# A dense expert unit after every third group of gathered tiles, both its layers ahead of the next pair's turning, and three additions a unit

## The chip, the cores and the metric

The kernel runs on one core of a Trainium2 chip. The metric is device microseconds of one execution, the median of three runs. A profile is one further execution; its rows count from the core's first instruction.

## The reference

2 x 1024 rows of 256 features are layer-normed and go through two branches whose product is added to the input. One branch is a projection with rotation, tanh, group norm and a transposition of each batch. The other is a feed-forward layer: a shared expert and 32 routed ones, six for each row.

```python
xn = _layernorm(x)
s = group_norm_rows(tanh(relu(rope_rotate(xn @ W_Q)) + hh_b)); s = swapaxes(s, -2, -1).reshape(B, T, C)
idx, w = _route(xn, Wr, br)                      # 6 of 32 experts a row, 4 of 8 groups of experts
def step(acc, ew):                               # over the 32 experts
    w1, w2, g = ew
    return acc + g[:, None] * (square(relu(xn @ w1.T)) @ w2.T), None
ffn = square(relu(xn @ Ws1.T)) @ Ws2.T + acc
out = x + s * silu(ffn)
```

## The kernel before

The 2048 rows are 16 tiles of 128. Five tiles are computed **densely**: each of the 32 experts is applied to all of their rows, with a gate per row. The other eleven are **routed**: a table in HBM (`xtab`) holds their rows, a list of 97 tiles of 128 slots sorted by expert says which row goes to which slot, and GpSimd (POOL) gathers each tile of slots with one indirect DMA (L614). A tile's results go back to a table `ytab`; at the end POOL gathers six results for every routed row (66 gathers, L623) and VectorE (DVE) adds them up, weighted (L1264).

All work of the feed-forward layer is a list of 74 **units**, `UNITS`, written out by `units()`. A unit is one expert on a block of dense rows ("dense"), half the shared expert ("shared"), or a group of four gathered tiles ("slots", 25 of them). Before: 8 early units, 10 dense ones (`LEAD`), the 25 slot groups (units 18 to 42, `LAST` = 42), and the remaining 31 dense units (43 to 73). Every engine has its own queue and walks the same list with a loop over k; it does in step k what the code places there, in that order, and waits on semaphores. What a step holds:

- **TensorE (PE)**, step k of the slot groups: `turn_slots(k + 1, 1)` transposes the second pair of tiles of the next group (L913, name `rot`); `first(k)`, the first layer of group k (L937 to L939, name `hp`; L949 to L951 for a dense unit); `second_slots(k - 2, 0)`, the second layer of the first pair of group k - 2 (L960, `rot`); `turn_slots(k + 2, 0)`; `second_slots(k - 2, 1)`. The second layer of a dense unit is `second_dense` (L988, name `dp`).
- The turned pairs and the second layers' results go in turn through three banks of PSUM (`rot`), so each writes only after the copy out of the third use before it: `turn_slots(k + 1, 1)` waits for the DVE's copy of `second_slots(k - 3, 0)`.
- **DVE**, step k: `relu(k)` (L1247 for a slot group, L1245 with the gate for a dense unit), then `leave_slots(k - 2, h)`, the copies out of the banks (L1257), then work of the other branch and, in the last stage, the additions of `adds_by(k)` (L1264) and `finish`.
- **ScalarE (ACT)**, step k: the copy of the turned second pair, the square of unit k (L680), the copy of the turned first pair (L694), every second group's second copy out (L709).
- **POOL**: gather a waits until tile a - 8 is turned (`t_done`), since its ring has eight places. The 66 final gathers wait until all of `ytab` is stored, and each until the addition five before it is done.
- Sixteen places elsewhere in the list are fixed by unit numbers: eight projections of the other branch (`queries`, L1002 to L1005) every third unit from 17 on, eight transpositions (`turn_branch`, L1017) every second unit from 41 on. `ADDS = (12, 5)` places 12 additions on 5 units, from unit `LAST` + 4 = 46 on; the last of the 66 stand at unit 73.

Of the kernel before, what the change touches and what calls it, by code (L numbers as in the profile page):

```python
# [48 lines left out]
GROUPS = (TILES + J - 1) // J  # L49
# [17 lines left out]
OHRING = 4  # L67
GRING = 3
LEAD = 10
ADDS = (12, 5)  # L70

W_SCALE = 64.0
WQ_SCALE = 256.0
# [10 lines left out]
def units():  # L84


    early = [("dense", BLOCKS[0], u) for u in range(NS)]
    early += [("shared", c, u) for c in ROUTED_CHUNKS for u in range(NS)]
    dense = [("dense", BLOCKS[0], u) for u in range(NS, N)]
    dense += [("dense", c, u) for c in BLOCKS[1:] for u in experts_at(c)]  # L90
    slots = [("slots", g, 0) for g in range(GROUPS)]
    return early + dense[:LEAD] + slots + dense[LEAD:], len(early)


def build(nc, x, w1, w2, wr, br, wq, hh_b, gn, cos, sin, consts, out, xtab, ytab, gtab):
    with ExitStack() as ctx:
# [209 lines left out]
        UNITS, EARLY = units()  # L306
        NU = len(UNITS)
# [11 lines left out]
        leaves = {}  # L319
# [25 lines left out]
        FIRST_SLOTS = EARLY + LEAD  # L345
# [15 lines left out]
        LAST = unit_at[("slots", GROUPS - 1, 0)]  # L361
# [48 lines left out]
        leaving = lambda k: [i for i in (k - 2, k - 1) if i in leaves and UNITS[i][0] == "slots" and left_at(i) == k]  # L410
# [217 lines left out]
        def _(act):  # L628
# [54 lines left out]
            def rows_hot(i):  # L683
                act.wait_ge(one_made, i + 1)
                nc.scalar.activation(one_a[:, i % OHRING], one_a[:, i % OHRING], ACT.Copy,
                                     scale=row_id[:, ROUTED[i]:ROUTED[i] + 1]).then_inc(one_ready, 1)

            def copy_slots(k, h):
                own = leaves[k][h]
                act.wait_ge(t_done, own[-1] + 1)  # L690
                if own[0] >= TRING:
                    act.wait_ge(l1_done, unit_at[("slots", (own[0] - TRING) // J, 0)] + 1)
                at = own[0] % TRING
                nc.scalar.activation(xt[:, at:at + len(own), :, :, :].rearrange("p a k h r -> p (a k) h r"),  # L694
                                     halves(bank_of["turn", k, h])[:, 0:len(own) * KC, :, :], ACT.Copy)\
                  .then_inc(xt_copied, len(own))
# [83 lines left out]
            for k in range(EARLY, END):  # L780
                if k + 1 < NU and UNITS[k + 1][0] == "slots" and len(leaves[k + 1]) > 1:
                    copy_slots(k + 1, 1)
                if k == LAST + 1:
                    for i in leaving(k):
                        if exit_by_act(i, 1):
                            leave_slots(i, 1)
                if 0 <= k - HOT_AT < len(HOT_PAIRS):
                    for i in HOT_PAIRS[k - HOT_AT]:
                        rows_hot(i)
                if k < NU:  # L790
                    square(k)
                if k + 2 < NU and UNITS[k + 2][0] == "slots":
                    copy_slots(k + 2, 0)
                leave_shared_of(k - 2)
                for b in range(1, len(BLOCKS)):
                    if k == GATES_AT[b]:
                        copy_gates(b)
                for s in HIGH_W.get(k, ()):
                    high_w(s)
                if k != LAST + 1:  # L800
                    for i in leaving(k):
                        if exit_by_act(i, 1):
                            leave_slots(i, 1)
                for p in pairs_at(k, BIAS_AT):
                    act.wait_ge(hpre_ready, p + 1)
                    nc.scalar.activation(hh, hpre, ACT.Tanh, scale=1.0 / WQ_SCALE).then_inc(hh_ready, 1)
                for p in pairs_at(k, MEAN_AT):
                    act.wait_ge(hd_ready, p + 1)
                    nc.scalar.activation(hh, hd_of(p), ACT.Square).then_inc(hsq_ready, 1)
                for p in pairs_at(k, SM_AT):  # L810
                    act.wait_ge(st_ready, p + 1)
                    for ch in range(KC):
                        op = nc.scalar.activation(turns_of(p // 2, ch)[:, :, 2 * (p % 2):2 * (p % 2) + 2],
                                                  bp[:, ch, :].rearrange("p (jj r) -> p r jj", jj=2), ACT.Identity,
                                                  scale=gn_sb[:, ch:ch + 1], bias=gn_sb[:, 2 + ch:3 + ch])
                    op.then_inc(sm_ready, 1)
                for c in BLOCKS:
                    if k == last_of[c] + 3:
                        leave_sum(c)
                for j in finishing(k):  # L820
                    silu_sum(j)

        @block.tensor
        def _(pe):
# [206 lines left out]
            for k in range(2, NU + 2):  # L1031
                if k == 3:
                    turn_chunk(NCH - 1)
                if k == 4:
                    pe.wait_ge(consts_ready, 2)
                    count_before(1)
                for b in range(len(BLOCKS)):
                    if k == GATES_AT[b]:
                        turn_gates(b)
                if k == 5:  # L1040
                    count_before(2)
                if k == COUNT_AT:
                    count_before(3)
                    count()
                if 0 <= k - PLACE_AT < len(HOT_PAIRS):
                    place(HOT_PAIRS[k - PLACE_AT])
                if k + 1 < NU and UNITS[k + 1][0] == "slots" and len(leaves[k + 1]) > 1:
                    turn_slots(k + 1, 1)
                if 2 <= k < NU and k != LAST + 1:
                    first(k)  # L1050
                if k == COUNT_AT:
                    bases()
                kind = UNITS[k - 2][0]
                if kind == "dense":
                    second_dense(k - 2)
                if kind == "shared" and k - 2 in leaves:
                    second_shared(k - 2)
                if k == COUNT_AT:
                    experts()
                for i in leaving(k):  # L1060
                    if i != LAST:
                        second_slots(i, 0)
                if k + 2 < NU and UNITS[k + 2][0] == "slots":
                    turn_slots(k + 2, 0)
                for i in leaving(k):
                    for h in range(i != LAST, len(leaves[i])):
                        second_slots(i, h)
                if k == LAST + 1:
                    first(k)
                for p in pairs_at(k, Q_AT):  # L1070
                    queries(p)
                for p in pairs_at(k, TURN_AT):
                    turn_branch(p)

        @block.vector
        def _(dve):
# [281 lines left out]
              .then_inc(wqlo_ready, 1)  # L1358

            for k in range(HOT_AT + len(HOT_PAIRS), END):  # L1360
                if k < NU and k != LAST + 1:
                    relu(k)
                for i in leaving(k):
                    for h in range(len(leaves[i])):
                        if not exit_by_act(i, h):
                            leave_slots(i, h)
                if k == LAST + 1:
                    relu(k)
                for s in range(POOL_STEPS, WSTEPS):
                    if k == PLACED - 1 + (s - POOL_STEPS) // 2:  # L1370
                        low_w(s)
                for c in range(2, NCH):
                    if k == WEIGH_AT(c):
                        weigh(c)
                for i in range(0, NR, 2):
                    if k == WK_AT(i):
                        slot_gates(i)
                for p in pairs_at(k, ROT_AT):
                    rotate(p)
                for p in pairs_at(k, BIAS_AT):  # L1380
                    add_bias(p)
                for p in pairs_at(k, MEAN_AT):
                    group_mean(p)
                for h in range(PAIRS // HALF):
                    if k == ROOT_AT(h):
                        group_root(0)
                    if 0 <= k - ROOT_AT(h) < NEWTON:
                        group_root(k - ROOT_AT(h) + 1)

                for p in pairs_at(k, VAR_AT):  # L1390
                    group_var(p)
                for p in pairs_at(k, NORM_AT):
                    group_norm(p)
                for n in range(adds_by(k - 1), adds_by(k)):
                    add(n)
                for j in finishing(k - 1):
                    finish(j)
# [49 lines left out]
```

## Time and profile before

| | |
|---|---|
| median of 3 runs | 379.11 us (378.57 to 380.47) |
| the profiled execution's own time | 378.85 us |
| its span, first to last instruction | 377.0 us |
| PE busy | 314.3 us, 83% of the span |
| DVE busy | 224.9 us, 60% |
| POOL busy | 204.7 us, 54% |
| mean granted TensorE clock | 0.958 |

1.85 us of the execution's own time lie outside the span. Busy times are sums over the span; the rows below take it apart by stage. The ends of matmuls are modelled by the profiler.

### The profile page before, as it was taken

To read this page: it belongs to the slowest core of one execution; us is meant where nothing else is said; L and a number is where in the kernel's file an instruction comes from. 1 tells how busy PE (TensorE), PEld (TensorE's weight loads), DVE (VectorE), ACT (ScalarE), POOL (GpSimd) and SP (SyncE) were. 2 spreads that over 40 slices of the span, in tenths; PEclk is the share of its full clock that TensorE was granted. 3 is DMA by queue.
4 is the path that set the end of the run, shared out by engine and by line. 5 is a ranking of instruction groups with operands and counts; after the bars stand their busy time and mean duration, and the time that the engine had idled before them with its cause. 6 is when DMAs were issued, how large, how long until landed. Compare 5 with 4: busy or idle time off the path is not lost.

```text
span 377.0 us, 6927 instructions
## 1 busy us (share of the span) xinstructions
PE 314.3 (83%) x2224; PEld 235.7 (63%) x2224; DVE 224.9 (60%) x585; ACT 178.1 (47%) x293; POOL 204.7 (54%) x226
## 2 busy tenths in 40 slices
PE   0679866999959779897989797999999989774995
PEld 0445644777747667675767575785777666553984
DVE  4758739796303385647467736577765666544466
ACT  3887796673514445445544545553352331212123
POOL 1956633803765666666565666202676667674450
PEclk9999899699998989999999999999999999995899
DMA  8266449313542446565656565446698656564352
GB/s 302 114 207 211 152 165 343 108 56 97 172 126 65 147 144 193 150 186 158 184 160 178 159 177 161 141 166 184 182 317 252 173 153 194 147 174 141 105 145 88
DMA packets 39651, 62.92 MB, mean 167 GB/s; under 512 B 5282, under 2 KB 25538, under 8 KB 39618
## 3 DMA queue, kind: packets, MB, share of 16 engines
q1 hardware_dynamic: 31794, 41.11, 33.2%
q0 software_dynamic: 7824, 21.38, 21.1%
q8 instruction: 20, 0.33, 0.4%
q14 instruction: 13, 0.11, 0.1%
HBM read 46.13 MB, written 16.33 MB: 166 GB/s over the span
## 4 chain that ended last, share of the span: by engine, by line
PE 43%; another core or an unknown queue 15%; DVE 15%; DVEq 7%; issue 6%; ACT 5%; DMA 5%; POOL 2%; ACTq 1%
PE dp L988 13%; PE hp L951 4%; PE rot L960 4%; PE hp L949 4%; PE hp L950 4%; DMA yk<-ytab,slot 4%; PE rot L973 3%; PE rot L913 2%; DVEq L1233 2%; DVE late L1257 2%; DVE xs L1264 1%; DVE hf L1245 1%; POOL yk L623 1%; ACT xh L642 1%
## 5 line engine op out<-in xcount | busy, mean ns | idle before, releaser
L614 POOL DMA_INDIRECT xgt<-xtab,ids x97 | 95.4, 983 | 67.9 <-PE rot L913 28.4
L680 ACT ACTIVATE hf<-hf 128x512 f32<-128x512 f32 (+2 forms) x74 | 45.8, 619 | 148.7 <-DVE hf L1245 76.6
L623 POOL DMA_INDIRECT yk<-ytab,slot x66 | 66.2, 1002 | 60.7 <-DVE xs L1264 22.2
L988 PE MATMUL dp<-w2s,hf 128*128 128x256 f32 x340 | 84.2, 393 | 3.9 <-issue 3.9
L988 PEld LDWEIGHTS dp<-w2s,hf 128*128 128x128 f32 x340 | 66.0, 197 | 15.8 <-issue 4.1
L1247 DVE TENSOR_SCALAR hf<-hp 128x512 f32<-128x512 f32 (+2 forms) x26 | 17.3, 666 | 63.0 <-remote 60.2
L960 PE MATMUL rot<-w2s,hf 128*128 x194 | 51.8, 393 | 3.4 <-issue 2.2
L694 ACT ACTIVATE xgt<-rot 128x1024 f16<-128x1024 f16 (+1 forms) x49 | 48.6, 1003 | 7.3 <-remote 5.3
L949 PE MATMUL hp<-xh,whi 128*128 128x512 f16 (+2 forms) x148 | 45.4, 323 | 7.0 <-DVE hf L1245 3.5
L1245 DVE SCALAR_TENSOR_TENSOR hf<-hp,gate_bc 128x512 f32<-128x512 f32 x40 | 27.6, 689 | 34.7 <-PE hp L951 20.7
L951 PE MATMUL hp<-xh,wlo 128*128 128x512 f16 (+2 forms) x148 | 45.7, 324 | 0.9 <-issue 0.8
L950 PE MATMUL hp<-xh,whi 128*128 128x512 f16 (+2 forms) x148 | 45.5, 324 | 0.5 <-issue 0.5
L913 PE MATMUL rot<-cst,xgt 128*128 128x128 f32 x194 | 31.5, 284 | 16.8 <-DVE late L1257 13.2
L937 PE MATMUL hp<-xgt,whi 128*128 128x128 f16 x194 | 43.1, 231 | 1.0 <-issue 0.9
L938 PE MATMUL hp<-xgt,whi 128*128 128x128 f16 x194 | 41.9, 225 | 0.0
L939 PE MATMUL hp<-xgt,wlo 128*128 128x128 f16 x194 | 41.8, 225 | 0.0
L1264 DVE SCALAR_TENSOR_TENSOR xs<-yk,wk,xs 128x256 f32<-128x256 f32 x66 | 31.8, 482 | 15.3 <-DMA yk<-ytab,slot 11.8
L960 PEld LDWEIGHTS rot<-w2s,hf 128*128 128x128 f32 x194 | 33.3, 190 | 10.5 <-issue 5.3
L913 PEld LDWEIGHTS rot<-cst,xgt 128*128 128x128 f32 x194 | 23.1, 143 | 26.3 <-DVE late L1257 18.6
L1257 DVE COPY late<-rot 128x512 f32<-128x512 f32 (+1 forms) x37 | 24.3, 676 | 3.7 <-PE rot L960 2.8
L937 PEld LDWEIGHTS hp<-xgt,whi 128*128 x194 | 19.4, 100 | 9.2 <-issue 1.5
L949 PEld LDWEIGHTS hp<-xh,whi 128*128 128x128 f16 x148 | 15.3, 103 | 15.2 <-issue 5.8
(162 smaller groups left out, 473.1 us busy)
## 6 DMA issues: line engine op xcount, KB each, us to landing
ytab<-late SPq DMA_DIRECT2D x48, 256.0 KB
gate_bc<-gtab SPq DMA_DIRECT2D x40, 256.0 KB
late<-in_w SPq DMA_DIRECT2D x17, 256.0 KB, 4.4
w2s<-in_w SPq DMA_DIRECT2D x8, 512.0 KB, 6.5
xs<-in_x SPq DMA_DIRECT2D x4, 512.0 KB, 4.7
xgt<-in_x SPq DMA_DIRECT2D x4, 512.0 KB
out<-xgt SPq DMA_DIRECT2D x16, 128.0 KB
xgt<-xtab,ids POOLq DMA_INDIRECT x97
```

The source lines that it names most:

```text
L614: nc.gpsimd.indirect_dma_start(xg[:, a % XRING, :], None, xtab, bass.IndirectOffsetOnAxis(ids[:, a:a + 1], 0))\
L623: nc.gpsimd.indirect_dma_start(yk[:, n % KRING, :], None, ytab, bass.IndirectOffsetOnAxis(slot[:, n // K, n % K:n % K + 1], 0))\
L680: nc.scalar.activation(hf[:, k % HRING, 0:width(k)], hf[:, k % HRING, 0:width(k)], ACT.Square, scale=1.0 / W_SCALE if UNITS[k][2] < NS and ...
L694: nc.scalar.activation(xt[:, at:at + len(own), :, :, :].rearrange("p a k h r -> p (a k) h r"), halves(bank_of["turn", k, h])[:, 0:len(own) ...
L913: mm = nc.tensor.transpose(turned_words(bank_of["turn", k, h])[:, q, kc, :], xg[:, a % XRING, kc * P:(kc + 1) * P], ident)
L937: nc.tensor.matmul(o, hi, xt[:, a % TRING, kc, HIGH, :], start=(kc == 0), stop=False)
L938: nc.tensor.matmul(o, hi, xt[:, a % TRING, kc, LOW, :], start=False, stop=False)
L949: nc.tensor.matmul(o, hi, xh[:, 0, kc, cols], start=(kc == 0), stop=False)
L950: nc.tensor.matmul(o, hi, xh[:, 1, kc, cols], start=False, stop=False)
L951: mm = nc.tensor.matmul(o, lo, xh[:, 0, kc, cols], start=False, stop=(kc == KC - 1))
L960: mm = nc.tensor.matmul(rot[:, bank_of["leave", k, h], q, :], hf[:, k % HRING, s * P:(s + 1) * P], w2_all[:, bass.ds(at[k][s], D)], start= ...
L988: mm = nc.tensor.matmul(dp[:, q // 2, q % 2, :], hf[:, k % HRING, cols], w2s[:, e, :], start=(e == 0 and q % 2 == 0), stop=(e == N - 1), s ...
```

## The change

The list of units is made anew: after every third slot group one dense unit, seven in all, at units 21, 25, 29, 33, 37, 41 and 45. The slot groups then are units 18 to 49 with those between, `LAST` is 49, and 24 dense units (50 to 73) remain behind. Within this stretch a dense unit's first layer and its second layer stand at the head of their PE steps, ahead of `turn_slots(k + 1, 1)`. DVE copies out the first pair of group k - 2 ahead of `relu(k)` and no longer behind it, and ACT copies the turned first pair ahead of the square. The additions begin at unit 53 and are three for each unit, the last at unit 74. The number of units, of gathers and of matmuls stays as it was.

```diff
-ADDS = (12, 5)
+FILL = (1, 3)
+ADDS = (3, 1)
...
-    slots = [("slots", g, 0) for g in range(GROUPS)]
-    return early + dense[:LEAD] + slots + dense[LEAD:], len(early)
+    out, n = early + dense[:LEAD], LEAD
+    for g in range(GROUPS):
+        out.append(("slots", g, 0))
+        if g * FILL[0] // FILL[1] != (g + 1) * FILL[0] // FILL[1] and g < GROUPS - 2:
+            out.append(dense[n])
+            n += 1
+    return out + dense[n:], len(early)
...
+                if k + 2 < NU and UNITS[k + 2][0] == "slots":
+                    copy_slots(k + 2, 0)
                 if k < NU:
                     square(k)
-                if k + 2 < NU and UNITS[k + 2][0] == "slots":
-                    copy_slots(k + 2, 0)
...
+                kind = UNITS[k - 2][0]
+                if FIRST_SLOTS <= k <= LAST and UNITS[k][0] == "dense":
+                    first(k)
+                if FIRST_SLOTS <= k <= LAST and kind == "dense":
+                    second_dense(k - 2)
                 if k + 1 < NU and UNITS[k + 1][0] == "slots" and len(leaves[k + 1]) > 1:
                     turn_slots(k + 1, 1)
-                if 2 <= k < NU and k != LAST + 1:
+                if 2 <= k < NU and k != LAST + 1 and not (FIRST_SLOTS <= k <= LAST and UNITS[k][0] == "dense"):
                     first(k)
...
-                if kind == "dense":
+                if kind == "dense" and not FIRST_SLOTS <= k <= LAST:
                     second_dense(k - 2)
...
             for k in range(HOT_AT + len(HOT_PAIRS), END):
+                for i in leaving(k):
+                    if i != LAST:
+                        leave_slots(i, 0)
                 if k < NU and k != LAST + 1:
                     relu(k)
                 for i in leaving(k):
-                    for h in range(len(leaves[i])):
+                    for h in range(i != LAST, len(leaves[i])):
```

The order of PE in the middle of the slot stage. Before, a step ends with a second layer (L960), and the next one begins with the turning of the second pair (L913); then the load of the expert numbers and the first layer follow:

```order
L960 MATMUL rot<-w2s,hf 128x256
L913 MATMUL rot<-cst,xgt 128x128 x4
L960 ISA
L960 MATMUL rot<-w2s,hf 128x256
L960 ISA
L960 MATMUL rot<-w2s,hf 128x256
L913 MATMUL rot<-cst,xgt 128x128 x4
L928 TENSOR_LOAD eoff
```

Of the change, the end of step 28 (a projection, here its last rows) and step 29, whose unit is dense; L919 is the old L913, L966 the old L960, L955 to L957 the old L949 to L951:

```order
L1010 MATMUL bp<-wqlo,xh 128x256
L1011 MATMUL bp<-wqhi,xh 128x256
L955 MATMUL hp<-xh,whi 128x512
L956 MATMUL hp<-xh,whi 128x512
L957 MATMUL hp<-xh,wlo 128x512
L955 MATMUL hp<-xh,whi 128x512
L956 MATMUL hp<-xh,whi 128x512
L957 MATMUL hp<-xh,wlo 128x512
L919 MATMUL rot<-cst,xgt 128x128 x4
L966 ISA
L966 MATMUL rot<-w2s,hf 128x256
```

The dense unit's first layer now stands between the last second layer of the step before and the turning. Two steps later its second layer (L994, the old L988) stands in the same place:

```order
L966 MATMUL rot<-w2s,hf 128x256
L966 ISA
L966 MATMUL rot<-w2s,hf 128x256
L994 MATMUL dp<-w2s,hf 128x256 x4
L919 MATMUL rot<-cst,xgt 128x128 x4
L934 TENSOR_LOAD eoff
```

The order of DVE. Before, in the middle of the slot stage, each step begins with the relu (L1247), and the copies out (L1257) follow:

```order
L1203 TENSOR_REDUCE late<-late 128x64
L1247 TENSOR_SCALAR hf<-hp 128x512
L1257 COPY late<-rot 128x512
L1231 TENSOR_TENSOR eq<-dest,top_s 128x384
L1234 TENSOR_TENSOR eq<-eq,gate 128x384
```

Of the change (L1268 is the old L1257, L1258 the old L1247, L1256 the old L1245), one step with a dense unit and its relu, then one with a slot group's:

```order
L1214 TENSOR_REDUCE late<-late 128x64
L1268 COPY late<-rot 128x512
L1256 SCALAR_TENSOR_TENSOR hf<-hp,gate_bc 128x512
L1268 COPY late<-rot 128x512
L1242 TENSOR_TENSOR eq<-dest,top_s 128x384
L1245 TENSOR_TENSOR eq<-eq,gate 128x384
L1247 TENSOR_REDUCE wk<-eq 128x12
L1198 SCALAR_TENSOR_TENSOR late<-scratch,hbs 128x2x64
L1199 SCALAR_TENSOR_TENSOR late<-bp,hbs 128x2x192
L1268 COPY late<-rot 128x512
L1258 TENSOR_SCALAR hf<-hp 128x512
```

The first copy out has moved ahead of the relu; the second one stays behind it.

## Rows read from the trace of the kernel before

**Rows 1.** The page: busy time of each engine, its share and instructions

```profile
PE 314.3 (83%) x2224; PEld 235.7 (63%) x2224; DVE 224.9 (60%) x585; ACT 178.1 (47%) x293; POOL 204.7 (54%) x226
```

**Rows 2.** Windows: stage, us, busy us (instructions) by engine, granted clock, DMA share, GB/s

```profile
119.30:252.50 133.20, 116.25 (x957) 91.03 (x956) 79.51 (x164) 67.90 (x92) 74.55 (x77) 0.99 0.55 161
...
260.80:338.00 77.20, 70.14 (x367) 49.89 (x365) 47.78 (x96) 23.68 (x44) 51.92 (x52) 1.00 0.67 198
338.00:352.00 14.00, 7.76 (x42) 6.30 (x43) 5.95 (x12) 3.47 (x7) 5.30 (x7) 0.51 0.36 105
352.00:377.00 25.00, 20.27 (x181) 17.62 (x179) 15.20 (x33) 5.90 (x13) 8.93 (x9) 0.98 0.44 127
```

**Rows 3.** Timeline of POOL (start, duration, idle before): two bursts' first gathers

```profile
176.29 0.95 POOL L614 DMA_INDIRECT xgt<-xtab,ids  x1 [1.46 <-PE rot L913]
...
182.47 0.95 POOL L614 DMA_INDIRECT xgt<-xtab,ids  x1 [1.48 <-PE rot L913]
```

**Rows 4.** Timeline of DVE in the same stretch

```profile
176.57 1.28 DVE L1257 COPY late<-rot 128x512 f32<-128x512 f32 x2
...
182.14 0.69 DVE L1247 TENSOR_SCALAR hf<-hp 128x512 f32<-128x512 f32 x1 [3.44 <-remote]
```

**Rows 5.** Timeline of PE in the same stretch, one step

```profile
177.30 0.66 PE L913 MATMUL rot<-cst,xgt 128*128 128x128 f32 x4 [1.19 <-DVE late L1257]
177.79 0.23 PE L937 MATMUL hp<-xgt,whi 128*128 128x128 f16 x1
...
179.84 1.12 PE L960 MATMUL rot<-w2s,hf 128*128 x4
...
182.10 0.27 PE L1002 MATMUL bp<-wqhi,xh 128*128 128x256 f16 x1
...
183.30 0.27 PE L1005 MATMUL bp<-wqhi,xh 128*128 128x256 f16 x1
```

**Rows 6.** Timeline of POOL, PE and DVE: last gather of slots, and after

```profile
238.63 0.95 POOL L614 DMA_INDIRECT xgt<-xtab,ids  x1 [1.45 <-PE rot L913]
...
242.34 1.13 PE L960 MATMUL rot<-w2s,hf 128*128 x4
242.39 0.69 DVE L1247 TENSOR_SCALAR hf<-hp 128x512 f32<-128x512 f32 x1 [0.85 <-PE hp L939]
```

**Rows 7.** Waits: engine and line, waited for, us in total, times, longest

```profile
DVE hf L1247 <- remote: 60.2, 20, 12.8
PEld rot L913 <- DVE late L1257: 18.6, 15, 2.7
POOL yk L623 <- DVE xs L1264: 22.2, 15, 4.4
```

**Rows 8.** Timeline of PE, a dense unit, and a transposition of the branch

```profile
91.94 0.38 PE L949 MATMUL hp<-xh,whi 128*128 128x512 f16 x1
...
93.23 1.89 PE L988 MATMUL dp<-w2s,hf 128*128 128x256 f32 x8
94.96 0.38 PE L949 MATMUL hp<-xh,whi 128*128 128x512 f16 x1
...
252.03 0.60 PE L1017 MATMUL bp<-cst,rows 128*128 128x128 f32 x4
```

**Rows 9.** Line L623: durations, first and last start of its 66 gathers

```profile
L623 POOL DMA_INDIRECT yk<-ytab,slot x66: 945/949/1187, 260.8 to 365.3; - x66
```

**Rows 10.** Timeline of POOL, PE and DVE in the last stage

```profile
293.57 1.13 POOL L623 DMA_INDIRECT yk<-ytab,slot  x1 [2.61 <-DVE xs L1264]
...
301.61 0.38 PE L951 MATMUL hp<-xh,wlo 128*128 128x512 f16 x1
...
307.20 0.69 DVE L1245 SCALAR_TENSOR_TENSOR hf<-hp,gate_bc 128x512 f32<-128x512 f32 x1 [3.14 <-remote]
308.55 1.13 POOL L623 DMA_INDIRECT yk<-ytab,slot  x1 [2.42 <-DVE xs L1264]
...
326.54 1.13 POOL L623 DMA_INDIRECT yk<-ytab,slot  x1 [2.45 <-DVE xs L1264]
```

More of the change, by code:

```diff
@@ L1052, in _ @@
                     bases()
-                kind = UNITS[k - 2][0]
-                if kind == "dense":
+                if kind == "dense" and not FIRST_SLOTS <= k <= LAST:
                     second_dense(k - 2)
```

## The prediction

> **What bounds the kernel now.** I began with the busy times of the page. PE works 314.3 us of the span [rows 1] and no other engine comes near it, so PE work alone sets a floor, and the question is where PE stands still. The windows by stage tell that [rows 2]. In the stage of slot groups (119.3 to 252.5) PE is busy 116.25 of 133.2 us: 17.0 us idle over 22 groups, 0.77 us a group. In the last stage it is busy 70.14 of 77.2 us (7.1 idle) from 260.8 to 338, and 7.76 of 14.0 (6.2 idle) at a granted clock of 0.51 from 338 to 352. Behind 352 it is 20.27 of 25.0.
>
> Two chains go beside PE. In the slot stage POOL starts a burst of four gathers at 176.29 and the next at 182.47, after 1.48 us for a turning [rows 3]. A group takes 6.18 us there. PE's own work for it, from the starts in one step, is 0.49 (turning, 177.30 to 177.79), 2.05 (first layer, to 179.84) and 2.26 (a second layer, a turning, a second layer, to 182.10), together 4.80 us; every third group adds a projection of some 1.3 us, the 182.10 to 183.30 and its last matmul [rows 5]. The mean is 5.23 us. PE and POOL are about equally near to being the bound, which is why idle time is spread so thinly. PE's stop is seen at its turning: 1.19 us for DVE's copy out [rows 5], and such waits sum to 18.6 us in 15 places [rows 7].
>
> Why is that copy late? DVE's relu heads its step. It starts at 182.14 after 3.44 us of waiting [rows 4], though the first layer it needs was followed by other matmuls from 179.84 on [rows 5]: 2.3 us late, and 0.33 us before POOL's next burst. These waits are DVE's largest, 60.2 us in 20 places [rows 7]. Behind the last gather of slots (238.63) the relu starts at 242.39, 0.05 us after the next matmul [rows 6]. So I read the 2.3 us as a signal of PE held while gathers are being worked off, not as PE work. The last stage has the same in large: a dense unit's first layer has its last matmul at 301.61, and the relu starts at 307.20, just ahead of a burst that starts at 308.55 [rows 10].
>
> A rule speaks against my reading. By the Trainium skill, "SBUF — State Buffer", section "Who interferes with whom", a DMA does not contend with a compute engine and PE waits for nobody, which would leave the gathers nothing to hold; the trace above disagrees in its timing, but does not show the path.
>
> In the last stage 66 gathers start from 260.8 to 365.3 [rows 9]: 65 intervals in 104.5 us, 1.61 us each. POOL waits 22.2 us in 15 places for an addition [rows 7]. From burst to burst it is 293.57, 308.55, 326.54 [rows 10].
>
> **The change, term by term.** My sum stands against the profiled execution's own 378.85 us (span 377.0), which is 0.26 under the median of 379.11.
>
> (1) Slot stage, added. A dense unit takes 3.02 us of PE, 91.94 to 94.96 from one first layer to the next [rows 8]. Seven are 21.1 us. The transpositions of the other branch stand at fixed unit numbers from 41 on, every second one; with `LAST` at 49 instead of 42, four more fall in the stage, 0.60 us each at 252.03 [rows 8], 2.4 us. Together +23.5.
>
> (2) Slot stage, covered. The idle 17.0 us can take this work up. A dense unit k brings a first layer in front of the turning in step k and a second layer in front of it in step k + 2: two of three group boundaries get 1.3 to 1.7 us of PE work (91.94 to 93.23, 93.23 to 94.96 [rows 8]) while DVE copies out, as much as the 1.19 us stop [rows 5]. The third boundary gets nothing. Two thirds of 17.0 are 11.3. Net of the stage: 23.5 − 11.3 = +12.2. Bounds: all 17.0 covered, +6.5; nothing covered, +23.5.
>
> (3) The order of DVE. The copy out ahead of the relu no longer waits for the held signal; it waits only for `second_slots(k - 2, 0)`, which stands directly behind the first layer. The pair of copies is 1.28 us [rows 4], one 0.64. The copy is thus free when the signals come in together, and it makes the relu up to 0.64 late if they don't; the relu then waits also for a second layer, about 1.0 us behind the first. The square behind the relu has a step's length until its own second layer, two steps later. I take nothing. If that cover is gone, it is 1 us in each of 22 groups, and that belongs to a rival below. The copy freed early is what helps the third boundary; I don't count it, since it is freed only when the same burst ends.
>
> (4) ACT's copy of a turned pair ahead of the square: at nothing. ACT is busy 67.9 of 133.2 us in the stage [rows 2]; the square comes 0.7 us later and has two steps. SP gets seven loads of gates among its stores of `ytab` rows; no engine waits long for either, nothing. DVE gets seven relus of 0.69 [rows 10], 4.8 us on an engine busy 79.5 of 133.2 [rows 2], nothing.
>
> (5) The last stage, removed. Seven dense units leave, 21.1 us of PE. The stage doesn't shrink by that, since 66 gathers and 66 additions stay: they, not PE, are then the bound. Gathers can go no faster than in a burst of the slot stage: four in 6.18 less 1.48 us of pause [rows 3], 1.2 us each; 65 of them are 78 us against 104.5, a gain of 26, which PE's 21.1 cuts to 21. No gain is the other bound. Between them I take the rate of the bursts as they are now, pauses with them: 293.57 to 308.55 and to 326.54 are 22 gathers in 33.0 us, 1.50 each [rows 10]. The mean of 1.61 holds the slow stretch with the block's change, at clock 0.51 [rows 2], which the new order leaves where it is in the list. 65 x 0.105 is −6.8 us. I stay near the slow end because the rate is made of a loop that the change does not cut: a gather waits for an addition, the addition stands in DVE's queue behind a relu, and the relu waits for a signal that the gathers hold. Three additions a unit instead of 2.4 loosen the loop only by letting more gathers go for each relu.
>
> Sum: 378.85 + 12.2 − 6.8 = 384.25; with the median's 0.26 it is 384.5, and I say **384**.
>
> **The rivals.**
>
> *Faster.* The dense units fill PE's idle time wholly: three groups of 6.18 are 18.5 us, and PE's three times 5.23 plus 3.02 are 18.7, so the stage grows by just 6.5 us. And the last stage, relieved of PE work, runs at 1.35 to 1.4 us a gather as it has three additions a unit: 65 x 0.235 = −15. Then 378.85 + 6.5 − 15 = 370. With growth 6.5 the break-even is a rate of 1.51, with 12.2 it is 1.42. For it: the pauses of 2.4 to 2.6 us for an addition [rows 10] come from the sparse additions. Against: a relu waiting 3 us and more takes the whole queue with it, whatever stands behind.
>
> *The same.* Growth and gain cancel, in any pair of these values: 377 to 381.
>
> *Slower, much.* The 2.3 us ahead of the relu are PE's real work, hidden from the modelled ends, or DVE's copy ahead of the relu costs its 1 us a group. Then nothing is covered: 378.85 + 23.5 − 6.8 = 395.5. The shortfall decides: above 11 us uncovered the change is beyond 390. Against it stand the 0.05 us behind the last gather [rows 6]. By the Trainium skill, "Perfetto Trace Analysis", section on the TensorE instruction, a matmul's end in a profile is an estimate and its semaphore is pushed only once PSUM has acknowledged, which would favour this rival; the same lag would then have to be seen without gathers too, and it isn't.
>
> *My forecast*, growth 10 to 15 and gain 4 to 9, gives 381 to 391.
>
> **How the numbers follow.** The forecast has a chance of 0.42, the faster rival 0.29, the same 0.18, the much slower 0.11. A change of 0.5%, 1.9 us, is about what a measurement of this kernel tells from none. Half and a little more lies beyond it on the slow side: 0.52; 0.18 within; 0.30 faster. The range must reach into the faster rival: from 370.5 up to 391 about 0.8 is held, the deep end of the faster rival and the slow one being left out. The likeliest case's own range is 381 to 391.
>
> **What the profile of the changed kernel would show.** The slot stage: its windows should give some 145 us, from the first slot group's first layer to the last's, PE idle 5 to 6 us in it. If it is near 140, everything was covered; near 155, nothing. Two boundaries in three without a wait for DVE at the turning, the third with one of about a microsecond; the total of that wait should fall from 18.6 to some 6. Relu should still start just ahead of POOL's next burst; if it starts right behind its first layer, my reading of the held signal is wrong. The last stage: first to last start of the 66 gathers in 98 us, 1.50 each, again in bursts with a pause of over 2 us, PE idle for more of it than now. A stretch under 92 us makes me wrong on the fast side. The low clock should stay short; if PE, starved, falls to half its clock for more than the 14 us of now, each such stretch costs PE as much again, and the result goes past 390. The tail behind the last gather (365.3 to 377) should stay at 11 to 12 us.

## The result, and the profile after

The changed kernel takes 390.03 us, median of 10 runs (385.49 to 393.8), the kernel before 378.49 us (374.84 to 380.84, 10 runs): a ratio of 1.0286, interval 1.0234 to 1.0338. It is slower by some 11 us. Ratios and intervals here are worked out from undisturbed runs alone, which for the changed kernel leaves out the three longest (392.5 to 393.8), so a ratio need not equal the quotient of two medians. The forecast was slower, 384, with a range from 370.5 to 391 and 381 to 391 for its likeliest case.

The profiled execution of the changed kernel took 388.36 us, span 386.6, against the 377.0 of before: 9.6 us to be found. It is 1.7 us quicker than the median of its kernel; that part of the difference no profile shows. The page's head, with PE busy less than in [rows 1]:

```profile
span 386.6 us, 6927 instructions
PE 309.9 (80%) x2224; PEld 235.2 (61%) x2224; DVE 228.0 (59%) x585; ACT 179.2 (46%) x293; POOL 202.6 (52%) x226
```

Windows of the changed kernel, cut where the last slot group's first layer starts (columns as in [rows 2]): the slot stage, what lies behind it, and two parts of that.

```profile
119.30:264.60 145.30, 129.34 (x1051) 103.70 (x1050) 89.90 (x187) 76.30 (x104) 74.06 (x77) 1.00 0.53 160
264.60:386.60 122.00, 88.33 (x523) 66.02 (x520) 63.66 (x130) 29.19 (x58) 65.04 (x66) 0.88 0.55 163
265.00:338.00 73.00, 59.68 (x280) 41.32 (x280) 37.72 (x76) 19.96 (x38) 41.43 (x43) 0.91 0.62 189
338.00:377.00 39.00, 27.73 (x237) 24.19 (x236) 20.60 (x43) 7.70 (x17) 22.76 (x24) 0.87 0.47 132
```

The same cut in the kernel before:

```profile
119.30:252.60 133.30, 116.35 (x959) 91.13 (x958) 79.61 (x164) 68.00 (x92) 74.55 (x77) 0.99 0.55 161
252.60:377.00 124.40, 106.36 (x633) 79.53 (x630) 75.04 (x153) 36.27 (x71) 66.16 (x66) 0.94 0.59 175
```

The slot stage grew by 12.0 us. Behind it PE has 18.0 us less to do, and the time fell by just 2.4. PE's idle time there went from 18.0 to 33.7 us, and the mean granted clock from 0.94 to 0.88. The final gathers show why (the row answers to [rows 9]):

```profile
L629 POOL DMA_INDIRECT yk<-ytab,slot x66: 945/949/1141, 273.7 to 376.9; - x66
```

First to last start is 103.2 us against 104.5: 1.59 us a gather instead of 1.61. The change there, seven units fewer beside the gathers and three additions a unit, is worth 1.3 us; another 2.0 were won behind the last gather (386.6 − 376.9 = 9.7 against 11.7), and the first gather starts 12.9 us later. 12.9 − 1.3 − 2.0 = 9.6.

The timelines of POOL, PE and DVE around one burst of the last stage, answering to [rows 10], here in the order of time:

```profile
319.94 0.95 POOL L629 DMA_INDIRECT yk<-ytab,slot  x1 [0.30 <-DVE xs L1275]
323.35 0.68 DVE L1256 SCALAR_TENSOR_TENSOR hf<-hp,gate_bc 128x512 f32<-128x512 f32 x1
327.46 0.95 POOL L629 DMA_INDIRECT yk<-ytab,slot  x1 [0.30 <-issue]
328.20 0.58 PE L994 MATMUL dp<-w2s,hf 128*128 128x256 f32 x1 [2.65 <-issue]
329.64 0.58 PE L994 MATMUL dp<-w2s,hf 128*128 128x256 f32 x1 [0.86 <-issue]
331.03 2.72 PE L994 MATMUL dp<-w2s,hf 128*128 128x256 f32 x6 [0.80 <-issue]
331.13 0.69 DVE L1256 SCALAR_TENSOR_TENSOR hf<-hp,gate_bc 128x512 f32<-128x512 f32 x1 [5.55 <-remote]
332.48 1.13 POOL L629 DMA_INDIRECT yk<-ytab,slot  x1 [4.07 <-DVE xs L1275]
```

The burst ends at 327.46; the relu starts at 331.13, after a wait of 5.55 us, though the last matmul of its first layer started at 325.33; the additions behind it free a place and the next burst starts at 332.48. PE, too, issues its matmuls one by one there with pauses for which the profile has no reason ("issue"). The loop of the prediction can be read there, with less PE work around it. What let the relu go is not named ("remote"). It waits for the load of its gates, too, but that was issued at 315.38, 15.8 us before it; the trace has no landing for it.

### The profile page after: what moved, and what is told of

Read it like the earlier page. It is cut to its first block, busy times and chain, and to the rows that moved or that the text cites. A ratio compares the mean times of both kernels' runs of the same rounds, so it can differ in the third digit from the quotient of the medians.

```text
span 386.6 us, 6927 instructions
## 1 busy us (share of the span) xinstructions
PE 309.9 (80%) x2224; PEld 235.2 (61%) x2224; DVE 228.0 (59%) x585; ACT 179.2 (46%) x293; POOL 202.6 (52%) x226
## 4 chain that ended last, share of the span: by engine, by line
PE 50%; DVE 10%; issue 9%; DMA 8%; another core or an unknown queue 7%; ACT 6%; POOL 4%; DVEq 4%; ACTq 1%; POOLq 0%
PE rot L966 10%; PE dp L994 9%; DMA yk<-ytab,slot 7%; PE rot L919 5%; POOL yk L629 4%; PE hp L957 4%; PE hp L955 3%; PE hp L956 3%; PE hp L943 3%; PE rot L979 3%; PE hp L945 2%; PE hp L944 2%; DVE hf L1256 2%; DVE xs L1275 1%
## 5 line engine op out<-in xcount | busy, mean ns | idle before, releaser
L994 PE MATMUL dp<-w2s,hf 128*128 128x256 f32 x340 | 88.4, 403 | 14.7 <-issue 13.8
L686 ACT ACTIVATE hf<-hf 128x512 f32<-128x512 f32 (+1 forms) x74 | 45.8, 618 | 115.4 <-DVE hf L1256 67.6
L629 POOL DMA_INDIRECT yk<-ytab,slot x66 | 65.0, 985 | 60.0 <-DVE xs L1275 21.8
L994 PEld LDWEIGHTS dp<-w2s,hf 128*128 128x128 f32 x340 | 67.8, 203 | 29.1 <-issue 16.8
L966 PE MATMUL rot<-w2s,hf 128*128 x194 | 52.7, 393 | 9.9 <-issue 7.8
L1256 DVE SCALAR_TENSOR_TENSOR hf<-hp,gate_bc 128x512 f32<-128x512 f32 x40 | 27.5, 688 | 41.8 <-remote 19.9
L955 PE MATMUL hp<-xh,whi 128*128 128x512 f16 (+2 forms) x148 | 46.5, 329 | 6.1 <-DVE hf L1256 3.9
L957 PE MATMUL hp<-xh,wlo 128*128 128x512 f16 (+2 forms) x148 | 46.9, 331 | 1.5 <-issue 1.5
L956 PE MATMUL hp<-xh,whi 128*128 128x512 f16 (+2 forms) x148 | 46.8, 331 | 0.9 <-issue 0.9
L966 PEld LDWEIGHTS rot<-w2s,hf 128*128 128x128 f32 x194 | 33.1, 190 | 18.3 <-issue 14.3
L1268 DVE COPY late<-rot 128x512 f32<-128x512 f32 (+1 forms) x37 | 25.1, 680 | 28.6 <-remote 14.2
L1258 DVE TENSOR_SCALAR hf<-hp 128x512 f32<-128x512 f32 (+2 forms) x26 | 17.1, 659 | 39.2 <-remote 28.4
L943 PE MATMUL hp<-xgt,whi 128*128 128x128 f16 x194 | 36.8, 222 | 2.4 <-issue 1.8
L945 PE MATMUL hp<-xgt,wlo 128*128 128x128 f16 x194 | 36.3, 219 | 0.8 <-issue 0.6
L944 PE MATMUL hp<-xgt,whi 128*128 128x128 f16 x194 | 36.3, 219 | 0.4 <-issue 0.4
L919 PE MATMUL rot<-cst,xgt 128*128 128x128 f32 x194 | 30.4, 277 | 3.7 <-issue 2.1
L919 PEld LDWEIGHTS rot<-cst,xgt 128*128 128x128 f32 x194 | 23.9, 142 | 10.8 <-issue 3.4
L955 PEld LDWEIGHTS hp<-xh,whi 128*128 128x128 f16 x148 | 15.6, 106 | 14.8 <-issue 5.6
L957 PEld LDWEIGHTS hp<-xh,wlo 128*128 128x128 f16 x148 | 15.8, 107 | 11.8 <-issue 3.6
```

The source lines that it names most:

```text
L629: nc.gpsimd.indirect_dma_start(yk[:, n % KRING, :], None, ytab, bass.IndirectOffsetOnAxis(slot[:, n // K, n % K:n % K + 1], 0))\
L686: nc.scalar.activation(hf[:, k % HRING, 0:width(k)], hf[:, k % HRING, 0:width(k)], ACT.Square, scale=1.0 / W_SCALE if UNITS[k][2] < NS and ...
L919: mm = nc.tensor.transpose(turned_words(bank_of["turn", k, h])[:, q, kc, :], xg[:, a % XRING, kc * P:(kc + 1) * P], ident)
L943: nc.tensor.matmul(o, hi, xt[:, a % TRING, kc, HIGH, :], start=(kc == 0), stop=False)
L944: nc.tensor.matmul(o, hi, xt[:, a % TRING, kc, LOW, :], start=False, stop=False)
L955: nc.tensor.matmul(o, hi, xh[:, 0, kc, cols], start=(kc == 0), stop=False)
```

## The experiments

The measured ratio is to the kernel before, run beside it on the same chip. The profile of a run is one execution and can lie to one side of its median. Line numbers in rows are those of each kernel.

**Copies behind the relu again.** The changed kernel with the old order on DVE and ACT:

```diff
+                if k < NU:
+                    square(k)
                 if k + 2 < NU and UNITS[k + 2][0] == "slots":
                     copy_slots(k + 2, 0)
-                if k < NU:
-                    square(k)
...
-                for i in leaving(k):
-                    if i != LAST:
-                        leave_slots(i, 0)
                 if k < NU and k != LAST + 1:
                     relu(k)
                 for i in leaving(k):
-                    for h in range(i != LAST, len(leaves[i])):
+                    for h in range(len(leaves[i])):
```

> The changed kernel with the orders of DVE and ACT as before the change (relu ahead of both copies out, square ahead of the copy of the turned pair); the list, PE's order and the three additions stay. Theory A, the copy out is late because it stands behind a relu whose signal is held: with it behind the relu again, the boundaries without a dense unit stop PE longer, and the slot stage grows by another 2 to 8 us; time 392 to 398. Rival, the place of the copy is worth nothing since the copy's own signal is held too: within 1.5 us of the changed kernel's 390.

Measured: 388.9 us (4 runs), ratio 1.0286 (1.0223 to 1.0349), to the digit that of the changed kernel. The rival holds: the place of the copies is worth nothing that shows in the time. The intervals would hide some 2 us, and in the one profiled execution the slot stage is 2.0 us longer (147.3) and the span 0.5, so it is not shown to be nothing to the microsecond.

**The new orders alone**, on the list of before (`FILL = (0, 1)`, `ADDS = (12, 5)` in the changed kernel).

> The list and the additions (12, 5) of before, with DVE's and ACT's new orders alone. Theory A, the early copy frees PE's turning: the 18.6 us of waits of the turning for DVE's copy shrink by a third or more, time 3 to 8 us below before. Rival 1, the copy's signal is held like the relu's: same as before within 2 us. Rival 2, the relu pays for the copy and for the second layer it now waits for, about 1 us in each of 22 groups: 5 to 20 us above before.

Measured: 377.9 us against 377.53, ratio 1.0005 (0.9971 to 1.0039). Theory A's gain and the second rival's loss both fall. The waits of the two kernels (engine and line, waited for, us, times, longest) show what happened: DVE's wait for the relu, 60.2 us in 20 places in [rows 7], has become two.

```profile
DVE late L1268 <- PE rot L966: 40.0, 19, 4.0
...
DVE hf L1258 <- remote: 22.0, 3, 12.3
...
PEld rot L919 <- issue: 13.8, 14, 2.1
...
PEld rot L919 <- DVE late L1268: 4.1, 3, 1.6
```

The same time is waited on DVE, now at the copy that stands first. Whatever heads the step takes the wait. On PE it is alike: theory A's waits of the turning for DVE's copy did fall, from 18.6 us to 4.1, by more than it asked, and bought no time, since the turning now stands 13.8 us for no reason that the profile names.

**Three additions a unit alone**, in the kernel before.

```diff
-ADDS = (12, 5)
+ADDS = (3, 1)
```

> The kernel before with three additions a unit instead of twelve on five, nothing else. Theory A, the rate of the 66 gathers is set by bursts and the pauses between them, not by how sparsely the additions stand: 1.55 to 1.65 us a gather, time within 2 us of before. Rival, the sparse additions hold the gathers back: 1.45 us or less, time 5 to 10 us below before.

Measured: 394.72 us against 377.53, ratio 1.0465 (1.0375 to 1.0555): slower by 17 us, which neither theory had. The gathers themselves do as theory A said, 99.5 us from first to last, 1.53 each:

```profile
L623 POOL DMA_INDIRECT yk<-ytab,slot x66: 940/946/1193, 260.5 to 360.0; - x66
```

But the span is 393.7. With three additions a unit they need 22 units, and the old list has six more behind them: these are put off to the end of the stage, and then come without cover. 33.7 us lie behind the last gather instead of 11.7, part of them at a low clock:

```profile
361.00:371.00 10.00, 7.54 (x50) 6.55 (x50) 3.59 (x7) 2.54 (x5) 0.10 (x1) 0.59 0.32 87
371.00:381.00 10.00, 10.00 (x111) 9.11 (x108) 4.35 (x9) 2.81 (x6) 0.00 (x0) 1.00 0.37 115
381.00:393.00 12.00, 8.50 (x59) 7.23 (x56) 3.75 (x8) 2.37 (x5) 0.00 (x0) 1.00 0.10 33
```

So the last stage is a stage of gathers: units that are spread over it cost next to nothing, units behind it are paid. In the changed kernel the three additions fit the shorter list and this cost does not arise.

**Six final gathers instead of 66**, in the changed kernel and in the one before:

```diff
-            for n in range(NR * K):
-                if n >= AHEAD:
-                    pool.wait_ge(yk_used, n - AHEAD + 1)
+            for n in range(KRING):
...
-                dve.wait_ge(yk_landed[n % KRING], 16 * (n // KRING + 1))
+                dve.wait_ge(yk_landed[n % KRING], 16)
```

> The changed kernel with only the first 6 of the 66 final gathers; all 66 additions stay and read those six tiles over again, so the output leaves the right sums out. Theory A, gathers hold PE's signals: without them each relu of the last stage starts within 0.2 us of the end of its first layer, the dense units go at 3.02 us, PE is idle for less than 6 us behind the slot stage, and the time is 356 to 364. Rival, the 2 to 5 us ahead of a relu are PE's own work that modelled ends hide: relus stay 2 us and more late, and the time is above 372.

> The kernel before with only the first 6 of the 66 final gathers, all 66 additions reading those tiles over again (the sums are wrong); the partner of the changed kernel with six gathers, which took 355.35 us. Theory A, the dense units' PE work behind the slot stage is hidden beside the gathers, so moving it gives nothing back; without the gathers PE sets the last stage and the move must pay: the old list then takes 361 to 367 us, 6 to 12 more than the changed one. Rival, the move costs by itself in either kernel: the old list takes 355 or less.

Measured: 355.35 us for the changed kernel (before on that chip 377.53), 359.97 us for the old list (before on that chip 374.02, a faster one), one run each; in ratios 0.941 and 0.962, which is 8 us between them on a kernel of 378; the two executions themselves lie 4.6 us apart. The windows behind the slot stage, first the changed kernel's (its slot stage ends at 264.4):

```profile
264.40:353.60 89.20, 78.53 (x523) 60.77 (x520) 63.27 (x130) 29.21 (x58) 5.67 (x6) 0.98 0.44 135
```

And the old list's, whose slot stage ends at 249.8 in this execution:

```profile
249.80:358.20 108.40, 100.77 (x633) 77.07 (x630) 75.03 (x153) 36.25 (x71) 5.96 (x6) 0.99 0.41 128
```

89.2 against 108.4: without the gathers, moving seven units forward does take 19.2 us off this stage, and more than pays for the slot stage (264.4 against 249.8, 14.6 us). With them it takes off 2.4. The old list's 359.97 lies a microsecond under what I had expected. By sign and rough size theory A holds, on one execution each. The relus' "remote" waits in the last stage are gone in the changed kernel's run. This run also took away the additions' waits for landings, so it doesn't part the held signals from the gathers' own time.

**Ten places instead of six for the final gathers**, in the changed kernel and in the one before:

```diff
-KRING = 6
-AHEAD = 5
+KRING = 10
+AHEAD = 9
```

> The changed kernel with ten places for the final gathers instead of six, and a gather that waits for the addition nine before it instead of five. Theory A, the rate of the last stage is a loop (a gather waits for an addition, that stands behind a relu, whose signal is held while gathers run), and the short ring closes it: with nine ahead the rate falls from 1.59 to 1.3 to 1.4 us a gather, and the time to 370 to 378. Rival, a longer ring only makes longer bursts, and so longer holds: 1.55 us a gather or more, time within 3 us of 389.

> The kernel before with the same longer ring. Theory A: the 66 gathers come nearer to PE's own 3.02 us a unit at 2.4 additions each, 1.26 to 1.45 us a gather, time 366 to 374. Rival, longer bursts hold PE's signals longer: no gain, 375 to 381.

Measured: 391.91 us, ratio 1.04 (1.0321 to 1.048), and 385.07 us, ratio 1.0203 (1.013 to 1.0276), against 378.65. The rival's sign holds, and more: the old kernel lost 6.4 us, beyond the 375 to 381 that the rival gave it. First to last gather is 100.5 and 105.0 us. From 285 us on the bursts of the old kernel hold 10 and 12 gathers, as many as with six places. The rival's longer bursts are thus not seen there; the pauses for an addition are longer, 3.0 to 3.6 us instead of 2.4 to 2.6:

```profile
300.05 1.13 POOL L623 DMA_INDIRECT yk<-ytab,slot  x1 [2.96 <-DVE xs L1264]
...
315.86 1.13 POOL L623 DMA_INDIRECT yk<-ytab,slot  x1 [3.43 <-DVE xs L1264]
...
334.48 1.12 POOL L623 DMA_INDIRECT yk<-ytab,slot  x1 [3.60 <-DVE xs L1264]
```

DVE's relu now waits up to 6.83 us at their ends:

```profile
333.13 0.69 DVE L1245 SCALAR_TENSOR_TENSOR hf<-hp,gate_bc 128x512 f32<-128x512 f32 x1 [6.83 <-remote]
```

In the changed kernel the longest such wait is 9.8 us. The units fall behind, and 18.1 us lie behind the last gather instead of 11.7 (383.3 − 365.2).

**Three ahead instead of five** (`AHEAD = 3`) in the kernel before.

> The kernel before with a final gather that waits for the addition three before it instead of five. Theory A (a longer ring made bursts and holds longer and cost 6.5 us, so a shorter one should help): bursts of fewer gathers, holds of PE's signals of 1 to 3 us instead of 3 to 5, time 372 to 377. Rival, with three ahead each burst pays its pause for fewer gathers: rate above 1.7 us a gather, time above 382.

Measured: 385.38 us against 374.02, ratio 1.0311 (1.0251 to 1.0372). The rival holds: 258.3 to 374.0 is 1.78 us a gather, as POOL now waits for an addition in 33 places:

```profile
POOL yk L623 <- DVE xs L1264: 38.2, 33, 3.5
```

Five ahead is better than three and than nine. With three, no relu of a dense unit has a "remote" wait (with five, 12.4 us in 4 places; with nine, 29.9 in 6), as theory A said, but the gathers come too slowly. The reasons are thus opposite ones.

**Eight gathers of slots instead of 97**, in the kernel before and in the changed one (the turnings read those eight tiles over and over):

```diff
-            for a in range(TILES):
-                if a >= XRING:
-                    pool.wait_ge(t_done, a - XRING + 1)
+            for a in range(XRING):
```

> The kernel before with only the first eight of the 97 gathers of slots; the turnings read those eight tiles over and over, so the routed outputs are wrong. Theory A, gathers hold PE's signals: the relu of a slot group starts within 0.3 us of its first layer, and the stage of 133.2 us shrinks to PE's busy 116 to 120; time 362 to 367. Rival, the 2.3 us ahead of the relu are PE's own work hidden by modelled ends: relu as late as before, stage above 128 us, time above 373.

> The changed kernel with only the first eight of the 97 gathers of slots, as in the run before it. Theory A: its slot stage is PE's busy 129.7 to 134 us instead of 145.7, 14 to 17 us above the same kernel with the old list, since dense units have no idle time left to cover; time 373 to 380. Rival, the dense unit's cost comes from its new places in the orders of the engines and not from its PE work: the stage stays within 3 us of 145.7.

Measured: 347.3 and 364.21 us (before 378.65), one run each. The slot stages, the old list first:

```profile
119.30:219.80 100.50, 99.40 (x910) 85.22 (x909) 76.46 (x158) 64.78 (x86) 0.00 (x0) 1.00 0.32 109
```

And the changed list:

```profile
119.30:242.40 123.10, 117.80 (x1020) 100.03 (x1019) 86.15 (x179) 72.48 (x99) 0.00 (x0) 1.00 0.31 102
```

Both are far below what theory A gave. Its sign is right, the sizes are not: the old stage ends 32.8 us earlier. But these windows do not hold the same work. Without gathers the third group's first layer starts at 114.04 and not at 119.34, so 5.3 us were won ahead of the window. From that first layer on, with the same 956 matmuls, before first:

```profile
119.30:252.45 133.15, 116.20 (x956) 91.00 (x955) 79.46 (x164) 67.85 (x92) 74.55 (x77) 0.99 0.55 161
```

```profile
114.00:219.45 105.45, 104.35 (x956) 89.70 (x955) 78.99 (x161) 68.39 (x91) 0.00 (x0) 1.00 0.32 106
```

27.7 us, of which 15.9 were idle rows and 11.8 sat in rows that count as busy. In a first layer whose 24 matmuls start over 1.34 us, against 2.05 in [rows 5], the relu follows at once:

```profile
164.37 0.22 PE L935 MATMUL hp<-xgt,whi 128*128 128x128 f16 x1
...
165.71 1.08 PE L958 MATMUL rot<-w2s,hf 128*128 x4
165.91 0.69 DVE L1245 TENSOR_SCALAR hf<-hp 128x512 f32<-128x512 f32 x1 [0.70 <-PE hp L937]
```

0.20 us behind, not 2.3, and it is no single case. In the kernel before, 17 of the 19 relus beside gathers start 2.4 to 2.7 us after the start of their layer's last matmul; without gathers 14 of 22 start after 0.25 us and none has a "remote" wait. The lateness of the relu comes with the gathers.

The stretch of the first layer does so only in part. From first to last start it is 1.78 us in the mean of 22 groups before and 1.50 without gathers, 1.60 and 1.35 on the changed list. A layer can be stretched without any gather, here to 1.52 us:

```profile
158.54 0.22 PE L935 MATMUL hp<-xgt,whi 128*128 128x128 f16 x1
...
160.06 0.22 PE L937 MATMUL hp<-xgt,wlo 128*128 128x128 f16 x1
```

And it can take the short 1.28 us beside them, as in 9 of 19 groups of the changed kernel:

```profile
172.06 0.22 PE L943 MATMUL hp<-xgt,whi 128*128 128x128 f16 x1
...
172.38 0.95 POOL L620 DMA_INDIRECT xgt<-xtab,ids  x1 [1.10 <-PE rot L919]
...
173.34 0.22 PE L945 MATMUL hp<-xgt,wlo 128*128 128x128 f16 x1
```

What stretches it is open. The lists differ by 22.6 us in the stage, close to the 23.5 summed for seven units and four transpositions, and by 12.0 with gathers in place. So 10.6 us of the added work was covered.

**One dense unit in six groups**: three units moved.

```diff
-FILL = (1, 3)
-ADDS = (3, 1)
+FILL = (1, 6)
+ADDS = (8, 3)
```

> The changed kernel with one dense unit behind every sixth slot group, three in all, and eight additions on three units. Theory A, a moved unit costs the slot stage its PE work less some 1.5 us of idle time that it covers, and gives back next to nothing: 3 units and two transpositions are 10.3 us less 4.5, the last stage's rate stays near 1.59: time 2 to 6 us above before, 380 to 385. Rival, so few units fit wholly into the idle time: stage within 2 us of before, time 375 to 379.

Measured: 383.07 us against 374.02, ratio 1.0263 (1.0198 to 1.0329): slower by 9, more than I expected and hardly less than with seven units. Its profiled execution is the fastest of its four runs (378.56 us) and shows only part of it: a slot stage of 138.4 us against 133.3, within the forecast of +5.8, and 98.9 us of gathers. Where the other 4 us of the median lie I can't say. That a few units would fit wholly into the idle time is out.

**The dense unit behind the turning**: PE's old order in the changed kernel.

```diff
-                if FIRST_SLOTS <= k <= LAST and UNITS[k][0] == "dense":
-                    first(k)
-                if FIRST_SLOTS <= k <= LAST and kind == "dense":
-                    second_dense(k - 2)
...
-                if 2 <= k < NU and k != LAST + 1 and not (FIRST_SLOTS <= k <= LAST and UNITS[k][0] == "dense"):
+                if 2 <= k < NU and k != LAST + 1:
```

> The changed kernel with PE's old order: a dense unit's first layer stands behind the turning of the next group's second pair, and its second layer behind the first layer of the step; the list, the additions and the orders of DVE and ACT stay. Theory A, the place at the head lets the dense unit's work cover the turning's wait for a copy out: without it the slot stage, 145.3 us in the changed kernel, grows by 3 to 8 us, and the time is 3 to 8 us above the changed kernel's (ratio to before 1.037 to 1.05). Rival, what a dense unit costs there is its PE work beside gathers, wherever it stands: stage and time within 2 us of the changed kernel's (ratio 1.023 to 1.034).

Measured: 386.78 us against 375.05, ratio 1.0311 (1.0275 to 1.0347), which overlaps the changed kernel's. The profiled execution is the quickest of five (383.81). Its slot stage, cut where the last slot group's first layer starts, is the same to a microsecond:

```profile
119.30:265.20 145.90, 131.87 (x1068) 106.80 (x1066) 89.89 (x186) 75.36 (x104) 74.32 (x77) 0.99 0.53 160
```

The rival holds. PE waits more often for the copy out at the turning (6.1 us instead of some 1.4), and less elsewhere.

First to last of the 66 gathers, in all kernels with six places and five ahead: 104.5, 103.2 (changed), 102.5 (copies behind), 102.4 (orders alone), 99.5 (three additions alone), 98.9 (one in six), 98.2 us (dense behind, 274.3 to 372.5). It moves by 6 us whatever stands beside it, while PE's work there differs by up to 18. Each figure is one execution, and executions of one kernel differ by 6 us as well (374.84 to 380.84 before), so the order among them says little.

## Why the prediction was right, and where it was off

Sign and range were right, the range by 1 us. The value was 6 us low: 3.5 us by the last stage, 0.7 by the slot stage, and 1.7 by which the median lies above the profiled execution.

**Slot stage, +12.2 (terms 1 and 2).** Measured 12.0 in the stage, and 12.9 to the first final gather. The added work of 23.5 measured 22.6 without gathers. The cover of 11.3 measured 10.6, but not as told. I had it at two of three boundaries, from the place of the dense layers ahead of the turning, and out of the idle 17.0 us. The profile was to show PE idle for 5 to 6 us; it shows 16.0. The turning's waits for DVE's copy did fall, from 18.6 us to 2.5, below the 6 that I gave, but PE now stands ahead of the second layers instead, which before had 5.3 us in 9 places:

```profile
PEld rot L966 <- issue: 14.3, 15, 2.1
...
PEld rot L919 <- DVE late L1268: 2.5, 3, 1.3
```

So the cover came out of busy rows, which rose by only 13.0 us (14.0 counted from 90 us on) against 23.5 us of added work: some 4 of the difference are the first layers (22 of them, 1.60 us each instead of 1.78), the rest I can't place. And the place at the head is worth nothing that shows, by the last run. That the number was right is luck: the slack beside gathers was 27.7 us, idle and busy rows together, of which a dense unit takes up a part wherever it stands. My PE step of 4.80 us held stretched rows that I took for PE's own work.

**Orders of DVE and ACT, nothing (terms 3 and 4).** Right, by two runs: 1.0005 alone, and no change beyond noise when taken back. The reason given, that one signal is held like the other, fits the moved wait: with the orders alone PE goes on from a second layer at 185.84, and the copy of it starts at 187.69, 0.27 us ahead of a burst.

**Last stage, −6.8 (term 5).** This is the term that was mis-sized. In the interval of the gathers it measured −1.3; with 2.0 behind the last gather, 3.3 in all. I took 1.50 us a gather from two bursts of before and left out the slow stretch at the block's change as if it wouldn't recur. The stretch recurred, longer: eleven gathers from 340.29 to 361.56 took 1.93 us each. The first 33 were hardly faster than before, 1.48 us each against 1.53. The bound of no gain was nearer. Of the loop (gather, addition, relu, held signal) the prediction said the change does not cut it. The six-gather pair shows that the gathers are where the gain went, 19.2 us without them and 2.4 with them; which link of the loop takes it is argued, not shown.

**The clock.** I said that starved stretches past 14 us at the low level would cost more. The mean in the last stage fell to 0.88, and between 323 and 353 three windows of 10 us have 0.67, 0.82 and 0.52:

```profile
323.00:333.00 10.00, 4.14 (x19) 3.13 (x20) 4.07 (x9) 1.56 (x3) 4.71 (x6) 0.67 0.36 117
333.00:343.00 10.00, 6.63 (x58) 5.73 (x57) 5.81 (x13) 1.35 (x3) 7.56 (x9) 0.82 0.57 156
343.00:353.00 10.00, 5.00 (x30) 4.39 (x31) 2.42 (x5) 1.91 (x4) 3.76 (x4) 0.52 0.38 107
```

PE stood still ahead of the first and of the last: 2.65 us ahead of the matmul at 328.20 and 8.37 us ahead of that at 348.00. Of the two levels, 1.2 and 2.4 GHz, the lower one then held for an estimated 29 us behind the slot stage against 15 before (the shortfalls of 0.12 and 0.06, doubled, of 122.0 and 124.4 us). No run parts the clock's share from the gathers', so that it cost anything there is argued, not shown.

**The rivals.** Faster needed all idle time covered and a rate under 1.51; neither came. The rival "much slower" took the 2.3 us for PE's real work; with eight gathers they vanish, so it falls. What stays open is whether gathers delay PE's signals, its instructions, or both: the pauses of single matmuls at 328.20 and 329.64 and the waits without a reason ahead of L966 speak for instructions, the relus that start 2.3 to 5.6 us behind finished matmuls for signals.

## What to carry over

Ask what each stage waits for before work is moved between stages: moved work costs where it lands unless that stage has slack, and gives back next to nothing where something else, here 66 gathers in a loop, sets the pace. Time that comes with transfers can hide inside rows that count as busy, so take the transfers away once and look how far the stage shrinks, over windows that hold the same work and over all groups rather than one. A reordering that only changes which instruction heads a queue moves the wait and not the time; and a change in density, such as the additions, must be counted to its last unit, for what is left behind the stage is paid in full.

## What was not expected of the hardware

Beside a stream of indirect gathers TensorE takes longer for the same work. 956 matmuls of the slot stage took 133.2 us beside gathers and 105.5 with 89 of them left out. Part of that can be the turnings' plain waiting for a tile to land, which the run takes away too. A first layer reads only tiles that are already turned and copied, and its mean still falls from 1.78 to 1.50 us, though single layers take 1.28 us beside gathers and 1.52 without. By the Trainium skill, "SBUF — State Buffer", section "Who interferes with whom", a DMA never contends with a compute engine and PE never waits on anyone. The section speaks of the ports of that memory; the rows show PE slower, but not that a port is the path, so they neither confirm nor refute it. Its signals are late as well, by over 2 us beside gathers.

The other surprise is that the ring for the gathers has a best depth: 1.78 us a gather with three ahead, 1.5 to 1.6 with five, and with nine no better rate but relu waits of up to 6.83 us in the old kernel and 9.8 in the changed one.
